# Attention heads in 32-row slots, with paired 32-row score products, in a Mamba, attention and mixture-of-LoRA tower

**Trace summary.** One profiled execution on the slowest core, in us unless ns is written; L12 is line 12 of the kernel. 1 busy time (PEld: TensorE's weight loads), 2 busy tenths in 40 slices (PEclk: granted clock), 3 DMA queues, 4 the chain that ended last, 5 costly groups with the idle time before them and its releaser, 6 DMA issues.

```text
span 4881.9 us, 59149 instructions
## 1 busy us (share of the span) xinstructions
PE 3539.0 (72%) x17344; PEld 2561.5 (52%) x17344; DVE 4206.5 (86%) x4212; ACT 2303.4 (47%) x4546; POOL 3289.9 (67%) x836
## 2 busy tenths in 40 slices
PE   4477777777777767778677777777777777777777
PEld 1255555555555555555555555555555555555555
DVE  6989888889888898888898888988888988889883
ACT  3445544545444455444454544554454545445543
POOL 4777666777667776667776677766677666767671
PEclk7788888888888889888888888888888888888888
DMA  1000000000000000000000000000000000000000
GB/s 62 10 1 13 13 13 14 13 1 13 13 14 13 1 13 13 14 13 13 1 14 13 13 14 1 14 13 13 14 11 3 13 13 14 13 1 13 3 3 6
DMA packets 22022, 56.62 MB, mean 12 GB/s; under 512 B 3292, under 2 KB 16796, under 8 KB 17564
## 3 DMA queue, kind: packets, MB, share of 16 engines
q1 hardware_dynamic: 18736, 49.80, 3.0%
q10 hardware_dynamic: 2924, 2.35, 0.1%
HBM read 42.47 MB, written 9.68 MB: 11 GB/s over the span
## 4 chain that ended last, share of the span: by engine, by line
DVE 36%; PE 21%; POOL 20%; issue 18%; ACT 3%; DVEq 1%; ACTq 0%; POOLq 0%; DMA 0%
POOL yacc L426 14%; DVE state L756 8%; PE PS L1087 6%; DVE state L749 5%; DVE cv L781 4%; DVE cv L778 4%; PE PS L1004 4%; DVE mpad L883 3%; POOL dt L467 3%; POOL dtx L470 3%; DVE bcrest L794 2%; DVE y L830 2%; PE PS L990 2%; DVE state L743 2%; PE PS L1063 2%
## 5 line engine op out<-in xcount | busy, mean ns | idle before, releaser
L426 POOL TENSOR_TENSOR yacc<-yacc,state 128x1182 f32<-128x1182 f32 x512 | 2083.7, 4070 | 1249.2 <-DVE state L749 1226.3
L756 DVE TENSOR_TENSOR_SCAN state<-abar,state 128x1182 f32<-128x1182 f32 x512 | 1510.0, 2949 | 0.0
L520 ACT ACTIVATE abar<-dt,negA 128x392 f32<-128x392 f32 x1536 | 839.1, 615 | 776.9 <-DVE state L756 745.6
L1087 PE MATMUL PS<-km,q 128*99 128x197 f32 x3072 | 621.0, 355 | 334.8 <-DVE mpad L883 332.9
L1110 PE MATMUL PS<-q,km 128*99 128x197 f32 x3072 | 662.9, 371 | 159.2 <-ACT o L674 114.9
L1087 PEld LDWEIGHTS PS<-km,q 128*99 128x99 f32 x3072 | 536.6, 178 | 425.9 <-DVE mpad L883 386.6
L749 DVE TENSOR_TENSOR state<-state,PS 128x1182 f32<-128x1182 f32 x512 | 704.8, 1377 | 10.3
L1110 PEld LDWEIGHTS PS<-q,km 128*99 128x99 f32 x3072 | 551.5, 186 | 256.0 <-ACT o L674 132.8
L437 POOL TENSOR_TENSOR state<-dtx,b_sb 128x1182 f32<-128x1182 f32 x128 | 486.0, 3797 | 178.7 <-ACT b_sb L533 178.7
L664 ACT ACTIVATE pT<-PS 99x394 f32<-99x394 f32 x768 | 364.5, 495 | 497.9 <-PE PS L1110 497.2
L743 DVE TENSOR_TENSOR state<-dtx,PS 128x1182 f32<-128x1182 f32 x384 | 525.4, 1369 | 81.1 <-POOL yacc L426 62.5
(11 more groups left out here) (127 smaller groups left out, 5793.3 us busy)
## 6 DMA issues: line engine op xcount, KB each, us to landing
xin<-in_x_dram SPq DMA_DIRECT2D x32, 1176.0 KB, 5.9
out_dram<-pT SPq DMA_DIRECT2D x32, 148.5 KB
out_dram<-pT SPq DMA_DIRECT2D x32, 147.0 KB
win_sb<-in_w_in_dram SPq DMA_DIRECT2D x1, 768.0 KB, 6.8
wqk_sb<-in_w_qk_dram ACTq DMA_DIRECT2D x1, 768.0 KB
wpatch_sb<-in_w_patch_dram SPq DMA_DIRECT2D x1, 576.0 KB, 4.8
wout_sb<-in_w_out_dram ACTq DMA_DIRECT2D x1, 288.0 KB
wv_sb<-in_w_v_dram ACTq DMA_DIRECT2D x1, 288.0 KB
```

The lines of the kernel that those rows point to most:

```text
L426: nc.gpsimd.tensor_tensor(flat(yacc), flat(yacc), flat(state[n % NU]), ALU.add).then_inc(state_summed, n_done.step(n))
L520: last = nc.scalar.activation(abar[n % NA][:, c, :, 1:], dt[b][:, c, :].rearrange("p (g t) -> p g t", g=G)[:, :, 1:], ACT.Exp, scale=negA[ ...
L756: nc.vector.tensor_tensor_scan(flat(state[n % NU]), abar[n % NA][:].rearrange("p c g t -> p (c g t)"), flat(state[n % NU]), 0.0, ALU.mult, ...
L1087: last = MM(PS[0:ROWS, bank(what), i * LTOK:(i + 1) * LTOK], q[:, j, cols(2 * g + qt)], km[:, h, g * LTOK:(g + 1) * LTOK], start=True, sto ...
```

**Starting point.**

| What | Value |
|---|---|
| Median of 3 runs | 4878.76 us |
| Lowest and highest | 4864.41 and 4884.38 us |
| Time of the profiled execution's span | 4881.9 us |
| TensorE matmul busy | 3539.0 us, 72% |
| TensorE weight load busy | 2561.5 us, 52% |
| VectorE busy | 4206.5 us, 86% |
| ScalarE busy | 2303.4 us, 47% |
| GpSimd busy | 3289.9 us, 67% |
| Chain that ended last | VectorE 36%, TensorE 21%, GpSimd 20%, issue 18% |

**Task.**

```python
qkv = qkv_base + sparse_out.reshape(b, s, 3 * d)
qkv = qkv.reshape(b, s, 3, H, head_dim).transpose(2, 0, 3, 1, 4)
q, k, v = (qkv[0], qkv[1], qkv[2])
attn = jax.nn.softmax(jnp.einsum('bhqd,bhkd->bhqk', q, k) * scale, axis=-1)
out = jnp.einsum('bhqk,bhkd->bhqd', attn, v)
out = out.transpose(0, 2, 1, 3).reshape(b, s, d)
return out @ W_proj.T + b_proj
```

**Patch.** Every head gets a slot of 32 rows, four to a chunk of 128, so that q and k have three chunks each instead of two. k is no longer copied once for each head under a mask, but once for each chunk. A score product reads only the 32 rows of its head's slot. The products are issued for two neighbouring heads in turn, each head into a PSUM bank of its own; a bank holds one head's two tiles of queries (or of keys) where it held two heads' one tile. The maxima go to the row behind the 16 of the head, and there are three transposed chunks and three additions to q instead of two. The weights of q and k are zeroed on the chip and loaded in 12 strided pieces.

```diff
@@ -113,7 +113,8 @@
         negA = sb("negA", [128, DC, NST])
         d_sb = sb("d_sb", [128, DC])
         wout_sb = sb("wout_sb", [128, DC, EMB])
-        wqk_sb = sb("wqk_sb", [128, 3, 2 * QC * 128])
+        wqk_sb = sb("wqk_sb", [128, 3, 2 * HC * 128])
+        wqk_slots = wqk_sb[:, :, :].rearrange("p c (h s) -> p c h s", s=HSLOT)
         wv_sb = sb("wv_sb", [128, 3, EMB])
         wgate_sb = sb("wgate_sb", [128, 2, NEXP])
         wdown_sb = sb("wdown_sb", [128, 2, 128])
...
@@ -161,15 +161,15 @@
         gs = sb("gs", [ROWS, NTILE])
         ad = sb("ad", [128, T])
         aw = sb("aw", [128, T])
-        km = sb("km", [128, HEADS, T])
-        q = sb("q", [128, QC, T])
+        kk = sb("kk", [128, HC, T])
+        q = sb("q", [128, HC, T])
         va = sb("va", [ROWS, NTILE, HEADS, HSLOT])
-        mpad = sb("mpad", [ROWS, NTILE, QC * 128])
+        mpad = sb("mpad", [ROWS, NTILE, HC * 128])
         pT = [sb(f"pT{k}", [ROWS, 2, HPC, LTOK]) for k in range(2)]
         wrank = pT[0][:].rearrange("p k h t -> p (k h t)")[:, 0:NTILE * 128]
         o = sb("o", [128, HC, T])
 
-        rinv = km[:, 0:HC, :]
+        rinv = kk[:, :, :]
         fin = pT[1][:].rearrange("p k h t -> p (k h t)")[:, 0:NTILE * EMB].rearrange("p (t e) -> p t e", e=EMB)
         eps_sb = sb("eps_sb", [ROWS, 1])
         square_sb = sb("square_sb", [128, 1])
...
@@ -225,24 +226,24 @@
         a_done = Order(steps)
 
         groups = [(g, j) for g in range(G) for j in range(HC)]
-        smax = [(g, qt, hp) for g in range(G) for qt in range(2) for hp in range(HEADS // 2)]
+        smax = [(g, h) for g in range(G) for h in range(HEADS)]
 
         uses = [("out0", "a", "norm1"), ("out1", "a", "norm3"), ("proj0", "z", "res0"), ("proj1", "z", "res1"),
                 ("h1T0", "a", "h1T0"), ("h1T1", "a", "h1T1"),
                 ("gate", "d", "gd"), ("down", "a", "down"), ("spread", "d", "aw"),
                 ("v0", "a", "v1"), ("v1", "a", "v3")]
-        for j in range(QC):
-            uses += [(f"k{j}", "a", f"k{j}{QPC - 1}"), (f"q{j}", "a", f"q{j}")]
+        for j in range(HC):
+            uses += [(f"k{j}", "a", f"k{j}"), (f"q{j}", "a", f"q{j}")]
         uses += [(f"s{k}", "d", f"max{k}") for k in range(len(smax))]
-        uses += [(f"m{j}", "d", f"qm{j}") for j in range(QC)]
+        uses += [(f"m{j}", "d", f"qm{j}") for j in range(HC)]
         seq = []
         for k in range(len(groups) + 1):
             if k < len(groups):
-                seq += [("t", k, kt, hp) for kt in range(2) for hp in range(2)]
+                seq += [("t", k, i) for i in range(HPC)]
             if k >= 1:
                 seq += [("pv", k - 1)]
         for s in seq:
-            uses.append(("t%d%d%d" % s[1:], "a", "e%d%d%d" % s[1:]) if s[0] == "t" else (f"pv{s[1]}", "a", f"o{s[1]}"))
+            uses.append(("t%d%d" % s[1:], "a", "e%d%d" % s[1:]) if s[0] == "t" else (f"pv{s[1]}", "a", f"o{s[1]}"))
         uses += [(f"r{j}", "a", f"lr{j}") for j in range(HC)]
         turn = {u[0]: k for k, u in enumerate(uses)}
 
...
@@ -334,18 +335,22 @@
 
 
         score_plan = [f"s{k}" for k in range(len(smax))]
-        value_plan = [("t%d%d%d" % s[1:]) if s[0] == "t" else f"pv{s[1]}" for s in seq]
+        value_plan = [("t%d%d" % s[1:]) if s[0] == "t" else f"pv{s[1]}" for s in seq]
+
+        score_pairs = [f"two_s{k}" for k in range(0, len(smax), 2)]
+        value_pairs = [(f"two_{w}" if w[0] == "t" else w) for w in value_plan if w[0] != "t" or w[2] in "02"]
 
         FRONT = {"patch", "xz", "conv", "silu", "raw", "series", "bc", "log", "large", "chosen"}
         TAIL = {"on", "proj", "res", "fin"}
         pe_plan = {0: ["patch0", "out0", "out1"], 1: ["proj", "patch1"], 2: ["h1T"],
-                   3: ["gate", "xz0", "spread"], 4: ["v", "k0", "q0", "xz1"], 5: ["k1", "q1", "xz2", "xz3"],
-                   6: score_plan[0:3] + ["xz4"] + score_plan[3:6] + ["xz5"], 7: score_plan[6:10],
-                   8: ["raw"] + score_plan[10:14], 9: score_plan[14:18] + ["bc"] + score_plan[18:24],
-                   10: ["m"] + value_plan[0:8], 11: value_plan[8:14], 12: value_plan[14:20],
-                   13: value_plan[20:26], 14: value_plan[26:28], 15: value_plan[28:30] + ["r"]}
-        act_plan = {1: ["norm"], 2: ["h1T"], 3: ["gate"], 4: ["v", "xz0", "fin", "k0", "q0", "xz1"],
-                    5: ["k1", "q1", "xz2", "xz3"], 6: ["xz4", "xz5"], 7: ["silu"], 8: ["raw"], 9: ["t000"],
+                   3: ["gate", "xz0", "spread"], 4: ["v", "k0", "q0", "xz1", "k1", "q1"],
+                   5: ["xz2", "k2", "q2", "xz3"],
+                   6: score_pairs[0:2] + ["xz4"] + score_pairs[2:3] + ["xz5"], 7: score_pairs[3:5],
+                   8: ["raw"] + score_pairs[5:7], 9: score_pairs[7:9] + ["bc"] + score_pairs[9:12],
+                   10: ["m"] + value_pairs[0:5], 11: value_pairs[5:8], 12: value_pairs[8:12],
+                   13: value_pairs[12:15], 14: value_pairs[15:17], 15: value_pairs[17:18] + ["r"]}
+        act_plan = {1: ["norm"], 2: ["h1T"], 3: ["gate"], 4: ["v", "xz0", "fin", "k0", "q0", "xz1", "k1", "q1"],
+                    5: ["xz2", "k2", "q2", "xz3"], 6: ["xz4", "xz5"], 7: ["silu"], 8: ["raw"], 9: ["t00"],
                     10: ["log"] + value_plan[1:8], 11: value_plan[8:17], 12: value_plan[17:23],
                     13: value_plan[23:26], 14: value_plan[26:30], 15: ["r"]}
         dve_plan = {0.6: ["yz"], 1.6: ["norm", "patch0"], 2: ["res"], 2.6: ["patch1"], 3: ["gate"],
...
@@ -487,14 +492,19 @@
         def _(act):
             loads = [(conv_sb[:], w_conv), (negA[:], a_log), (sel_f32[:], sel),
                      (wbc_sb[:], w_proj_bc), (wraw_sb[:], w_proj_dt), (wdt_sb[:], w_dt), (bdt_sb[:], b_dt),
-                     (d_sb[:], d_param), (wout_sb[:], w_out), (wqk_sb[:], w_qk),
+                     (d_sb[:], d_param), (wout_sb[:], w_out),
                      (wv_sb[:], w_v), (wgate_sb[:], w_gate), (wdown_sb[:], w_down), (wo_sb[:], w_o),
                      (res0_sb[:], res0), (res1_sb[:], res1), (id_sb[:], ident),
-                     (swap_sb[:], swap), (kmask_sb[:], kmask), (vmask_sb[:], vmask), (rev_sb[:], rev)]
+                     (swap_sb[:], swap), (vmask_sb[:], vmask), (rev_sb[:], rev)]
             assert len(loads) == NLOADS
             for dst, src in loads:
                 act.dma_start(dst, src).then_inc(s_load, 16)
-            act.wait_ge(s_load, 16 * NLOADS)
+            act.wait_ge(s_setup, 2)
+            for m in range(4):
+                for c in range(3):
+                    act.dma_start(wqk_slots[:, c, 6 * m:6 * m + 6, 0:HD],
+                                  w_qk[:, c, 128 * m:128 * m + 6 * HD].rearrange("p (h d) -> p h d", d=HD)).then_inc(s_load, 16)
+            act.wait_ge(s_load, 16 * (NLOADS + 12))
 
             def tables(number):
 
...
@@ -643,18 +653,16 @@
                 if what[0] == "k" and len(what) == 2:
                     j = int(what[1])
                     act.wait_ge(attn_pe, a_pe.count(a, what))
-                    for i in range(QPC):
-                        nc.scalar.activation(km[:, j * QPC + i, :], PS[:, bank(what), 0:T], ACT.Copy,
-                                                        scale=kmask_sb[:, i:i + 1]).then_inc(attn_act, a_act.step(f"k{j}{i}"))
+                    nc.scalar.activation(kk[:, j, :], PS[:, bank(what), 0:T], ACT.Copy).then_inc(attn_act, a_act.step(what))
                 if what[0] == "q" and len(what) == 2:
                     j = int(what[1])
                     act.wait_ge(attn_pe, a_pe.count(a, what))
                     nc.scalar.activation(q[:, j, :], PS[:, bank(what), 0:T], ACT.Copy).then_inc(attn_act, a_act.step(what))
                 if what[0] == "t":
-                    k, kt, hp = (int(c) for c in what[1:])
+                    k, i = (int(c) for c in what[1:])
                     act.wait_ge(attn_pe, a_pe.count(a, what))
 
-                    if what == "t100" and a.has(-1):
+                    if what == "t10" and a.has(-1):
                         act.wait_ge(s_out, a.times(32, 0))
                     if k >= 2:
                         act.wait_ge(attn_pe, a_pe.count(a, f"pv{k - 2}"))
...
@@ -662,8 +670,7 @@
                         if a.has(-1):
                             act.wait_ge(attn_pe, a_pe.count(a.plus(-1), f"pv{len(groups) + k - 2}"))
                     nc.scalar.activation(
-                        pT[k % 2][:, kt, 2 * hp:2 * hp + 2, :].rearrange("p h t -> p (h t)"),
-                        PS[0:ROWS, bank(what), 0:T], ACT.Exp, scale=SCALE).then_inc(attn_act, a_act.step("e" + what[1:]))
+                        pT[k % 2][:, :, i, :], PS[0:ROWS, bank(what), 0:T].rearrange("p (k t) -> p k t", k=2), ACT.Exp, scale=SCALE).then_inc(attn_act, a_act.step("e" + what[1:]))
                 if what[:2] == "pv":
                     k = int(what[2])
                     g, j = groups[k]
...
@@ -702,6 +709,9 @@
```

(85 more changed lines are left out.)

**Effect.** The kernel now needs 6.0% more time.

| What | Before | After |
|---|---|---|
| Median time of four runs | 4872.81 us | 5163.75 us |
| Lowest and highest | 4864.41 and 4884.38 us | 5160.66 and 5170.34 us |
| Ratio | | 1.060 (1.0574 to 1.0626) |
| Span of the profiled execution | 4881.9 us | 5158.8 us |
| Granted clock, mean of the span | 0.850 | 0.713 |

A forecast was written before the change was run, and what follows sets the result against it. VectorE was taken as the limit around the change. Per pair, -1.0 + 0.5 + 1.4 gave about +0.9 us, taken as +0.5, times 32 pairs: +16 us; with +10 us at the start, the forecast was 4903 us, range 4860 to 4955.

The forecast's parts named there:

- no measurable difference or a small loss: Whole kernel: chance 0.42 of a time within 0.5% of before, 0.44 of slower.
- +16 and +10 us: Whole kernel: +0.5 us a pair times 32 pairs gives +16 us; q and k weight loads at the start add +10 us.
- VectorE is the limit around the change, and PE time counts only where a maximum waits for it: Score stretch and the next: VectorE busy 30.43 of 31.80 and 16.86 of 17.00 us, so other saved PE time gains nothing.
- I estimate 1.0 us lost in the first burst and 0.4 us in a later one: Bursts of maxima: a pair needs two of three PSUM banks free, so products wait; +1.4 us in the sum.
- The 1.0 us a pair that the sum took off: Two bursts of maxima drawn out by the PE: at most 1 us a pair comes back with paired products.
- a third addition to q, plus 0.5 us: VectorE's path: maxima added to q in three operations instead of two, where two take 1.04 us; plus 0.5 us.
- 12 strided loads at the start, plus 10 us: Kernel start, once: q and k weights come in 64-byte pieces, issued after the last load; plus 10 us.
- nothing for ScalarE's lighter load: ScalarE loses nine masked k copies of about 0.6 us each, but is busy only 17.30 of 34.60 us; counted as nothing.
- The strongest way to the other side: Paired products overlap fully, no maximum waits, state updates come about 1.5 us a pair sooner: 4840 us; chance of faster 0.14.

The follow-up runs named there:

- run 32: No follow-up run: the words come from "to run 32-row products", the changed kernel's score products reading 32 rows instead of 128; that kernel took 5163.75 us, ratio 1.060.

**Why the prediction was wrong.**

The prediction was 4903 us, within 4860 to 4955 us, with no measurable difference or a small loss as the likely outcomes. The kernel took 5163.75 us against 4872.81 us, a ratio of 1.060. The prediction's own terms, +16 and +10 us on 4878.76 us, add up to 4904.8 us and not to 4903 us, which changes nothing.

**The main cause.** The products that feed the row maxima read 32 rows instead of 128. In the 41 us of a pair in which VectorE takes these maxima, the clock granted to TensorE (the PE) fell from 0.90 to 0.71, and each change between 128-row and 32-row matmuls costs PE time of its own. VectorE, the busiest engine, then waits for the PE: 245 us for score products over the span, 10 us before. With each head's products issued by themselves and not in pairs, 32 rows for the first products (those for the maxima) against 128 rows changed the ratio from 1.0117 to 1.0564, that is 4.5%. The two kernels are 208 us apart. VectorE's maxima wait 123 us longer (166.7 against 43.6 us), and its scans, which now begin later beside GpSimd's work, take 92 us longer (1590.5 against 1498.3 us). The other cause is the pairing, which holds two of three PSUM banks. The two overlap, so the share of each depends on which is undone first: 32 rows cost 2.5% with pairs (1.060 against 1.0347) and 4.8% without (1.0564 against 1.0089), pairs cost 2.6% at 128 rows and 0.4% at 32. A kernel with 128 rows in these products sums four heads, so it measures the time and is no replacement.

**Step: VectorE is the limit around the change, and PE time counts only where a maximum waits for it.** This held, also against intuition. With only the second products (those for the exponentials) reading 32 rows, the clock was at 0.50 in the stretch of the exponentials and the ratio was 1.0117 against 1.0089 with 128 rows for both kinds: VectorE, busy 21.26 of 21.40 us there, hid it.

**Step that failed: "I estimate 1.0 us lost in the first burst and 0.4 us in a later one".** A burst is a run of maxima that VectorE takes one after the other. The mechanism, that a pair needs two of three banks, was seen, but priced for two bursts with matmul times of before. Measured were 245.1 / 32 = 7.7 us a pair of waits for score products, against 10.0 / 32 = 0.3 us before: 0.36 to 1.25 us in nearly every burst, and 2 us behind the six matmuls for B and C. Pairing alone, at 128 rows and a clock of 0.867, cost 2.6% (1.0347 against 1.0089), about 125 us or 3.9 us a pair, more than the whole 1.4 us of the estimate. With 32 rows pairing the first products cost 0.3% with the second ones paired and 1.0% with them head by head: the waits were 82 and 116 us longer with pairs, but the scans 79 us shorter in both. The 1.0 us a pair that the sum took off for maxima that no longer wait did not come either: they wait 235 us more over the span.

**What the sum left out: the clock.** It took matmul durations of before as given and never asked what the change does to the granted clock. At the lower level of 1.2 GHz the untouched matmuls between the scores slow down too: the six of the delta projection from 2.25 to 3.85 us, the six of B and C from 2.15 to 3.55 us, 3.0 us a pair together. The PE was not idle more: it is busy 3800.7 us against 3539.0 us. What it did before the clock fell was to run 32-row products; with 128 rows in the same order the mean clock returned from 0.713 to 0.867. The Trainium skill, "TensorE: Matmul & The Clock Gate", Part 1, says that the clock is throttled by default, and that activity releases it. The traces show its two levels, and add that a busy PE can be at the lower one: in the stretch of the exponentials it was busy 12.69 of 17.20 us, mostly with 32-row products, at a granted clock of 0.50.

**What else it left out: the change of form.** With extra 128-row products put ahead of each head's 32-row ones, leaving and re-entering the 32-row form took about 0.34 us at the higher clock and 0.5 us at the lower. The Trainium skill, "TensorEngine Tiling (Array Packing)", section "Key Properties", says "Changing tiling mode (not just tile) drains the TensorE"; the trace agrees, with that price. In the score stretch (from the first maximum to the last addition to q) 32-row groups stand between 128-row matmuls six times a pair, so an estimate from these prices is 2.0 to 3.0 us of PE time a pair, of which part is hidden. Where one group can be taken apart, the clock is the larger part: issued head by head, the group for B and C took 4.19 us up to the next score product, and 1.98 us with the first products at 128 rows, and its six matmuls at the lower clock account for 2.0 of these 2.2 us. For the whole stretch the division is not shown. Adding one 128-row product a head gave a ratio of 1.1487 and adding two gave 1.1259, where the clock in the stretch was 0.58 and 0.85; more work in less time shows that the clock is on the path, but not how large its share is in the changed kernel.

**Step: a third addition to q, plus 0.5 us.** Two took 1.04 us and three take 1.89 us, and the wait ahead rose from 0.74 to 1.10 us: plus 1.2 us. Of this, 0.7 us goes with the lower clock, since head by head with the first products at 128 rows the three took 1.52 us behind a wait of 0.74 us. So the term was right for the clock of before.

**Step: 12 strided loads at the start, plus 10 us.** Somewhat high: ScalarE's first operation moved from 18.30 to 22.59 us, 4.3 us, and the first scan from 68.5 to 74.6 us, 6.1 us once. With 128 rows and no pairs the first scan began at 78.2 us, 9.7 us later than before, so the start differs by some us from kernel to kernel.

**Step: nothing for ScalarE's lighter load.** Its busy time fell from 2303.4 to 2171.6 us, and the kernel with neither 32 rows nor pairs, which keeps that gain, is still 0.9% slower than before. In that kernel the maxima wait 43.8 us for score products against 10.0 us before; the third addition, the third transposed chunk and the start are in the rest too. It was not taken apart further.

**The strongest way to the other side**, full overlap and no waiting maximum, failed although the overlap came (eight matmuls of 32 rows in 0.91 us, where four of 128 rows took 0.91 us before): a faster pair is of no use where it may not start until a maximum is done.

**What to carry to other kernels.**

When a change shrinks the part of the array that a matmul uses, price it at both levels of the clock, and price the untouched matmuls of the same stretch too; a packing that lets products overlap can lose more to the clock than it gives. Count how often the PE would change between row counts, and keep products of one form together. Before pairing work across buffers, write down for each item which reader it waits for: with three banks, a pair waits for the reader two back instead of three back, and the engine that was never kept waiting is kept waiting at every burst.

**What the runs showed of the hardware.**

- Neighbouring slots overlap without being issued in pairs: with the products head by head, twelve 32-row matmuls of three heads took 0.93 us at the higher clock, as long as four of one head (0.91 us). The interleaved order was not needed for the overlap.
- The granted clock was 0.50 throughout the stretch of the exponentials with TensorE busy 12.69 of 17.20 us (9.81 us of it in 32-row score products), and 0.92 in the kernel before with it busy 11.58 of 17.60 us (10.22 us in 128-row ones). Head by head, with the first products at 128 rows, it was 0.50 with TensorE busy 17.73 of 21.40 us when the second ones read 32 rows, and 0.86 with it busy 18.41 of 22.00 us when they read 128. Busy time in the profile does not predict the clock.
- A late VectorE operation can cost more than its delay. With the products head by head, a scan that began behind a GpSimd multiplication took 4.13 us, and the multiplication 2.54 us; with the first products at 128 rows the scan began 0.09 us ahead of it, and took 2.61 us while GpSimd took 4.88 us. Over the span the scans took 1590.5 us in the one and 1498.3 us in the other. The two engines hold each other up. Which one pays is no simple rule of who starts first: in the changed kernel a GpSimd addition that began 0.32 us ahead of a scan took 5.41 us, and the scan 2.61 us.
